# Layer norm statistics computed on ScalarE by its accumulator, and the values' second part taken by VectorE from the PSUM bank

### What is the reference?

```python
def _layernorm(x, axis=-1, eps=1e-05):
    m = jnp.mean(x, axis=axis, keepdims=True)
    v = jnp.var(x, axis=axis, keepdims=True)
    return (x - m) / jnp.sqrt(v + eps)

def _L0_attn_ref(x, Wq, Wk, Wv, Wo, Wf1, Wf2, Wg1, Wg2, norm_weight):   # x: 2 x 4096 x 256, 16 heads of 16
    q, k = silu(x @ Wq), silu(x @ Wk)
    v = x @ Wv
    f = sigmoid(x @ Wf1 @ Wf2)
    # along the 4096 tokens, for each head: S = f * S + k (outer) v ;  o = q @ S
    g = sigmoid(x @ Wg1 @ Wg2)
    og = rms_norm(o * g) * norm_weight
    return og @ Wo

x = x + _L0_attn_ref(_layernorm(x), ...)
x = x + _L0_ffn_ref(_layernorm(x), ...)
```

### What was edited?

The mean and variance of both layer norms were made on VectorE by `bn_stats` and `bn_aggr` (8 and 8 instructions a step), and GpSimd added epsilon, took the power -0.5 and made minus mean times rstd. Now ScalarE makes the sum in a pass of `Copy` with the accumulator, the mean from it, the sum of squares in a pass of `Square`, and adds epsilon; GpSimd only takes the power; ScalarE makes the bias of the normalisation. On ScalarE's list the first norm's statistics of step n+2 stand ahead of the second `forget` of step n, and those of the second norm of step n-1 right behind it, ahead of the evacuations of the query. The values' rest `v_r` (value minus its bf16 part) was made by GpSimd from `v_f` at units 13 and 14; VectorE now makes it from the PSUM bank at units 11 and 13, and TensorE waits for it before it writes that bank again.

```diff
             def head_rstd(n):
                 pool.wait_ge(s_var, n + 1)
-                nc.gpsimd.tensor_tensor(veps[:], mv[:, :, 1], eps4[:], ALU.add)
-                pool.drain()
-                nc.gpsimd.tensor_tensor(rstd[:], veps[:], mhalf[:], ALU.pow)
-                pool.drain()
-                nc.gpsimd.tensor_tensor(mr[:], mv[:, :, 0], rstd[:], ALU.mult)
-                pool.drain()
-                nc.gpsimd.tensor_tensor(nmr[:], zero[:], mr[:], ALU.subtract).then_inc(s_rstd, 1)
+                nc.gpsimd.tensor_tensor(rstd[:], veps[:], mhalf[:], ALU.pow).then_inc(s_rstd, 1)
...
-            def rest(n, g):
-                pool.wait_ge(s_ppfree, n * PP_STEPS + 3 + g)
-                nc.gpsimd.tensor_tensor(v_r[:, g, :], v_f[:, g, :], v_p[:, 0, g, :], ALU.subtract).then_inc(s_vr, 1)
...
-                    if tail and u == 21:
+                    if tail and u == 24:
                         tail_rstd(n - 1)
...
+            def head_stats(n):
+                if not none_before(n):
+                    act.wait_ge(s_ppfull, (n - 1) * PP_STEPS + 2)
+                    act.wait_ge(s_nmr, n)
+                act.wait_ge(s_xin, n * 16 + 16)
+                for s in range(SUB):
+                    i = nc.scalar.activation(xn[:, s, :], x_in[:, s, :], ACT.Copy, scale=-1.0 / E, accum_out=less[:, s:s + 1])
+                i.then_inc(s_less, 1)
+                act.wait_ge(s_less, n + 1)
+                nc.scalar.activation(shift[:], less[:], ACT.Copy, scale=E ** -0.5).then_inc(s_shift, 1)
+                act.wait_ge(s_shift, n + 1)
+                for s in range(SUB):
+                    i = nc.scalar.activation(xn[:, s, :], x_in[:, s, :], ACT.Square, bias=shift[:, s:s + 1], scale=E ** -0.5,
+                                             accum_out=var[:, s:s + 1])
+                i.then_inc(s_sum, 1)
+                act.wait_ge(s_sum, n + 1)
+                nc.scalar.activation(veps[:], var[:], ACT.Identity, bias=eps[:, 0:1]).then_inc(s_var, 1)
...
             def head_norm(n):
                 act.wait_ge(s_rstd, n + 1)
-                if not none_before(n):
-                    act.wait_ge(s_ppfull, (n - 1) * PP_STEPS + 2)
+                for s in range(SUB):
+                    i = nc.scalar.activation(nmr[:, s:s + 1], less[:, s:s + 1], ACT.Copy, scale=rstd[:, s:s + 1])
+                i.then_inc(s_nmr, 1)
+                act.wait_ge(s_nmr, n + 1)
...
-            def during(n, b, tail, head):
+            def during(n, b, tail, head, ahead):
...
                 if head:
                     values(n + 1, 1 - b)
                     second_part(n + 1)
+                if ahead:
+                    head_stats(n + 2)
                 forget(n, b, 1)
+                if tail:
+                    tail_stats(n - 1)
                 if head:
                     query(n + 1, 1 - b, 0)
                     query(n + 1, 1 - b, 1)
-                if tail:
-                    tail_norm(n - 1)
                 tail_sq(n, 0)
                 if head:
                     keys(n + 1, 1 - b, 0)
                 if tail:
+                    tail_norm(n - 1)
+                if head:
+                    keys(n + 1, 1 - b, 1)
+                if tail:
                     tail_x2t(n - 1)
                 if head:
-                    keys(n + 1, 1 - b, 1)
                     gates(n + 1, 1 - b)
                     forget(n + 1, 1 - b, 0)
...
             turned(0, 0)
+            head_stats(1)
             values(0, 0)
...
             tail_rms(2 * STEPS - 1)
+            tail_stats(2 * STEPS - 1)
             tail_norm(2 * STEPS - 1)
...
-            def head_stats(n, half):
-                if half == 0:
-                    dve.wait_ge(s_xin, n * 16 + 16)
-                for s in (2 * half, 2 * half + 1):
-                    nc.vector.bn_stats(st[:, s, :], x_in[:, s, :])
...
+            def head_rest(n, b, g):
+                dve.wait_ge(s_ppfree, n * PP_STEPS + 3 + g)
+                nc.vector.scalar_tensor_tensor(v_r[:, g, :], pp[(b * PP_STEPS + 2 + g) % 2][:], w_scl[:, 4:5], v_p[:, 0, g, :],
+                                               ALU.mult, ALU.subtract).then_inc(s_vr, 1)
...
-                    if head and u == 0:
-                        head_var(n + 1)
...
+                    if head and u in (11, 13):
+                        head_rest(n + 1, 1 - b, (u - 11) // 2)
...
-                    if tail and u in (17, 18):
-                        tail_x1(n - 1, u - 17)
-                    if tail and u in (19, 20):
-                        tail_stats(n - 1, u - 19)
-                    if tail and u == 21:
-                        tail_var(n - 1)
+                    if tail and u in (16, 17):
+                        tail_x1(n - 1, u - 16)
                     if u == 20:
                         tail_gate(n, b, 0)
-                    if stats and u in (29, 31):
-                        head_stats(n + 2, (u - 29) // 2)
-                    if tail and u in (27, 28):
-                        tail_low(n - 1, u - 27)
+                    if tail and u in (29, 30):
+                        tail_low(n - 1, u - 29)
...
                 elif step < 9:
+                    if step in (4, 5) and 0 in halves:
+                        pe.wait_ge(s_vr, n * EG + step - 3)
...
-                        if u in (25, 26):
-                            tail_x2t(n - 1, u - 25)
+                        if u in (27, 28):
+                            tail_x2t(n - 1, u - 27)
...
-                        if u in (12, 17):
-                            head(n + 1, 1 - b, 4, ((u - 12) // 5,))
+                        if u in (13, 17):
+                            head(n + 1, 1 - b, 4, ((u - 13) // 4,))
```

More of the change, by code:

```diff
@@ L116, in attention @@
         mhalf = sb("mhalf", [P, SUB])
-        eps4 = sb("eps4", [P, SUB])
         x_in = sb("x_in", [P, SUB, E])
         x_res = sb("x_res", [P, SUB, E])
-        st = sb("st", [P, SUB, 6])
-        mv = sb("mv", [P, SUB, 2])
+        less = sb("less", [P, SUB])
+        shift = sb("lshift", [P, SUB])
+        var = sb("lvar", [P, SUB])
         veps = sb("veps", [P, SUB])
         rstd = sb("rstd", [P, SUB])
-        mr = sb("mr", [P, SUB])
         nmr = sb("nmr", [P, SUB])
-        zero = sb("zero", [P, SUB])
         xn = sb("xn", [P, SUB, E])
@@ L145, in attention @@
         x1 = sb("x1", [P, SUB, E])
-        st2 = sb("st2", [P, SUB, 6])
-        mv2 = sb("mv2", [P, SUB, 2])
+        less2 = sb("less2", [P, SUB])
+        shift2 = sb("lshift2", [P, SUB])
+        var2 = sb("lvar2", [P, SUB])
         veps2 = sb("veps2", [P, SUB])
         rstd2 = sb("rstd2", [P, SUB])
-        mr2 = sb("mr2", [P, SUB])
         nmr2 = sb("nmr2", [P, SUB])
@@ L164, in attention @@
         s_xres = sem("s_xres")
+        s_less = sem("s_less")
+        s_shift = sem("s_shift")
+        s_sum = sem("s_sum")
+        s_nmr = sem("s_nmr")
+        s_less2 = sem("s_less2")
+        s_shift2 = sem("s_shift2")
+        s_sum2 = sem("s_sum2")
+        s_nmr2 = sem("s_nmr2")
         s_var = sem("s_var")
@@ L342, in _ @@
             nc.gpsimd.memset(mhalf[:], -0.5)
-            nc.gpsimd.memset(eps4[:], LN_EPS)
             nc.gpsimd.memset(eps[:], LN_EPS)
-            nc.gpsimd.memset(zero[:], 0.0)
             nc.gpsimd.memset(ones4[:], 1.0)
@@ L355, in head_rstd @@
                 pool.wait_ge(s_var, n + 1)
-                nc.gpsimd.tensor_tensor(veps[:], mv[:, :, 1], eps4[:], ALU.add)
-                pool.drain()
-                nc.gpsimd.tensor_tensor(rstd[:], veps[:], mhalf[:], ALU.pow)
-                pool.drain()
-                nc.gpsimd.tensor_tensor(mr[:], mv[:, :, 0], rstd[:], ALU.mult)
-                pool.drain()
-                nc.gpsimd.tensor_tensor(nmr[:], zero[:], mr[:], ALU.subtract).then_inc(s_rstd, 1)
+                nc.gpsimd.tensor_tensor(rstd[:], veps[:], mhalf[:], ALU.pow).then_inc(s_rstd, 1)
             def tail_rstd(n):
                 pool.wait_ge(s_var2, n + 1)
[L366 to L372, removed]
-            def rest(n, g):
-                pool.wait_ge(s_ppfree, n * PP_STEPS + 3 + g)
-                nc.gpsimd.tensor_tensor(v_r[:, g, :], v_f[:, g, :], v_p[:, 0, g, :], ALU.subtract).then_inc(s_vr, 1)
+                nc.gpsimd.tensor_tensor(rstd2[:], veps2[:], mhalf[:], ALU.pow).then_inc(s_rstd2, 1)
             def third_part(n, g):
@@ L409, in heavy @@
                         head_rstd(n + 1)
-                    if head and u in (13, 14):
-                        rest(n + 1, u - 13)
                     if head and u in (18, 19):
                         third_part(n + 1, u - 18)
-                    if tail and u == 21:
+                    if tail and u == 24:
                         tail_rstd(n - 1)
             head_rstd(0)
-            for g in range(EG):
-                rest(0, g)
             for g in range(EG):
@@ new lines, in tail_stats @@
+            def tail_stats(n):
+                if not none_before(n):
```

(38 more changed lines are left out.)

### What did one profiled run look like?

One profiled execution on the slowest core, in us unless ns is written; L12 is line 12 of the kernel. 1 busy time (PEld: TensorE's weight loads), 2 busy tenths in 40 slices (PEclk: granted clock), 3 DMA queues, 4 the chain that ended last, 5 costly groups with the idle time before them and its releaser, 6 DMA issues.

```text
span 3186.1 us, 104568 instructions
## 1 busy us (share of the span) xinstructions
PE 2895.5 (91%) x39299; PEld 2090.5 (66%) x39299; DVE 2756.3 (87%) x8365; ACT 1724.1 (54%) x2869; POOL 1950.9 (61%) x2324
## 2 busy tenths in 40 slices
PE   5788888888888757499999999999999999999999
PEld 2343444343444336288888888888888888888888
DVE  4888898889898845599999999999999999999996
ACT  3333343333343222276777676776677677767664
POOL 4998999989999820255555555555545555555554
PEclk8899999989999876699999999999999999999999
DMA  4233332333232221000000000000000000000000
GB/s 150 89 100 102 91 95 87 97 103 102 91 95 81 90 65 53 17 15 23 23 23 18 21 22 23 17 21 23 23 21 18 22 23 23 18 21 22 23 15 16
DMA packets 118569, 157.74 MB, mean 50 GB/s; under 512 B 15168, under 2 KB 82656, under 8 KB 117568
## 3 DMA queue, kind: packets, MB, share of 16 engines
q1 hardware_dynamic: 118208, 152.10, 15.6%
HBM read 105.92 MB, written 33.55 MB: 44 GB/s over the span
## 4 chain that ended last, share of the span: by engine, by line
PE 55%; DVE 2%; issue 1%; POOL 0%; DVEq 0%; POOLq 0%; ACT 0%
PE ps_h L1678 7%; PE ps_a L1692 7%; PE ps_o L1703 7%; PE ps_o L1704 7%; PE ps_o L1705 7%; PE ps_h L1680 7%; PE ps_h L1679 7%; PE ps_s L1657 5%; PE ps_s L1654 1%; DVE i L1754 0%; DVE stage L1825 0%; DVE uh L1812 0%; DVEq L1816 0%; PE ps_s L1666 0%; DVE vl L1815 0%
## 5 line engine op out<-in xcount | busy, mean ns | idle before, releaser
L1491 POOL TENSOR_TENSOR gp<-stage,gp 128x512 f16<-128x512 f32 x512 | 594.1, 1161 | 883.4 <-DVE uh L1812 515.9
L1678 PE MATMUL ps_h<-ext,down_t 128*128 128x128 f16 x4096 | 715.7, 220 | 0.5 <-ACT stage L1577 0.5
L1679 PE MATMUL ps_h<-ext,down_t 128*128 128x128 f16 x4096 | 714.2, 219 | 0.0
L1680 PE MATMUL ps_h<-ext,down_t 128*128 128x128 f16 x4096 | 714.1, 219 | 0.0
L404 POOL TENSOR_TENSOR prod<-state,q_s 128x512 f32<-128x512 f32 x512 | 644.2, 1271 | 88.9 <-DVE state L708 86.8
L873 PE MATMUL o_ps<-prod,red 128*128 128x512 f32 x1024 | 563.9, 635 | 106.9 <-DVE og L638 105.0
L1577 ACT ACTIVATE stage<-ps_h,scl 128x512 f32<-128x512 f32 x512 | 351.1, 686 | 495.8 <-PE ps_h L1680 485.7
L1703 PE MATMUL ps_o<-up_s,gp 128*128 128x256 f16 x2048 | 558.5, 273 | 5.6 <-POOL gp L1491 3.6
L1704 PE MATMUL ps_o<-up_s,gp 128*128 128x256 f16 x2048 | 558.5, 273 | 0.0
L1705 PE MATMUL ps_o<-up_s,gp 128*128 128x256 f16 x2048 | 558.5, 273 | 0.0
L708 DVE TENSOR_TENSOR_SCAN state<-fb,carry,kv 128x512 f32<-128x512 f32 x320 | 401.5, 1269 | 48.4 <-POOL prod L404 34.8
(11 more groups left out here) (225 smaller groups left out, 5411.0 us busy)
## 6 DMA issues: line engine op xcount, KB each, us to landing
v_d<-v_dram SPq DMA_DIRECT2D x192, 256.0 KB
v_s<-v_p SPq DMA_DIRECT2D x192, 64.0 KB, 2.0
x_in<-in_L_attn_x SPq DMA_DIRECT2D x16, 512.0 KB, 3.9
v_dram<-v_f SPq DMA_DIRECT2D x16, 512.0 KB, 3.1
x_res<-in_L_attn_x SPq DMA_DIRECT2D x16, 512.0 KB, 6.3
x2t_dram<-x2t SPq DMA_DIRECT2D x16, 512.0 KB, 3.6
x_dram<-x SPq DMA_DIRECT2D x16, 512.0 KB, 4.4
exs<-x2t_dram SPq DMA_DIRECT2D x64, 128.0 KB, 2.0
```

What stands on the lines that cost most here:

```text
L1491: nc.gpsimd.tensor_tensor(gp[i][:, 1, :, ts], gh[i][:, j], gp[i][:, 0, :, ts], ALU.subtract).then_inc(s_gl, 1)
L1678: nc.tensor.matmul(out_k, down_t[:, 0, c, l, :], xt[i][:, 0, c, :], start=c == 0, stop=False)
L1679: nc.tensor.matmul(out_k, down_t[:, 0, c, l, :], xt[i][:, 1, c, :], start=False, stop=False)
L1680: last = nc.tensor.matmul(out_k, down_t[:, 1, c, l, :], xt[i][:, 0, c, :], start=False, stop=c == EG - 1)
```

### What were the times without the change?

| | us |
|---|---|
| median of 3 runs | 3185.77 (3185.33 to 3185.87) |
| the profiled execution: its own time, its span | 3189.09, 3186.1 |
| one step of the attention (the gate's product at 602.32 to the one at 670.36) | 68.0 |
| busy in the 200 us from 600: TensorE, VectorE, ScalarE, GpSimd | 175.6, 177.1, 73.9, 181.6 |

### What happened to the run time?

Slower: a run takes 6.1% more time than it did.

The changed kernel takes 3377.79 us (median of 4 runs, 3376.01 to 3386.24) against 3185.63 us of the kernel before (4 runs): a ratio of 1.0608, 95% interval 1.059 to 1.0627. It is slower by 192 us, about three times the 60 us that were forecast. Its profiled execution has a span of 3375.8 us.

The account below looks back on a forecast made before the run. No engine is full; VectorE's recurrence, with two gaps of about 3 us, sets the step. Terms +6.1, -1.5, +1.0, -1.7 give +3.9 us, 55 in 14 steps; with +9 and -3 at the ends, +61: 3246 us, range 3206 to 3276.

Parts of the forecast that it names:

- The statistics ahead of the forget factors' copy: On ScalarE ahead of unit 16's scan: eight passes (4.2 us) plus small instructions, waits and accumulator reads, 5.8 us a step.
- TensorE's wait for VectorE's rest of the values: At unit 13, TensorE held until VectorE's rest is done: some 0.3 us more, within the +6.1 us at the forget.
- The second norm's statistics on VectorE ahead of the gate at unit 20, now gone: VectorE no longer makes the statistics that stood ahead of the gate: -1.5 us a step.
- The query's evacuation behind the second norm's statistics: On ScalarE, the query's evacuation, and with it TensorE's next bank, comes after the second norm's statistics: +1.0 us a step.
- The end of the step: Start and end of the step together: no aggregation, no head statistics, an earlier normalisation, -1.7 us a step.
- The ends: Outside the 14 steps: filling the pipeline and its last tail cost some 9 us; the last two steps give back 3.
- The rival: Scan 16 not bound by ScalarE, statistics fit its idle time, VectorE's 2.5 us shortens 16 steps: 3146 us; faster 0.10.

Follow-up runs that it names:

- the moved places alone: Kernel before, bn_stats kept, with only the second norm's power at unit 24, normalisation behind the first key evacuation, transposes at 27 and 28, low parts at 29 and 30: 3329.77 us.

### Why the direction was right and the size was not

**What the slowdown is.** The step of the attention was to grow by 3.9 us and went from 68.26 to 81.92 us, by 13.7. The largest part is a late input of TensorE: GpSimd's power of the second layer norm was moved from unit 21 to unit 24, while TensorE's transposes, which need it, stand at unit 27. TensorE stood still there for 5.45 us a step and then ran on at half clock (a granted clock of 0.50). With the power alone put back to unit 21 the kernel took 3248.11 us instead of 3377.79; with the moved places alone, in the kernel before, it took 3329.77 us instead of 3186.86. The smaller part is ScalarE's copy of the forget factors for units 16 to 31, which had to wait 4.28 us behind the new statistics in ScalarE's list; with it put first the kernel took 3283.24 us. With both places put back (both repairs, below) it took 3180.65 us against 3185.99, and a step was as long as before.

**The statistics ahead of the forget factors' copy (forecast +5.8 us): mechanism right, size 4.28 us.** The prediction read the gap ahead of unit 16's scan as a wait for ScalarE, though the row named GpSimd, because the scan began 0.13 us after the copy ended. That held: in the changed kernel the row names ScalarE, and the gap went from 3.17 to 7.45 us. I took 5.8 us for the statistics; they are 4.28: the eight passes, which start 0.40 us apart with `Copy` and 0.50 with `Square`, reads of the accumulator included, come to 3.6 us, and all else to 0.7 us where I had allowed 1.6. For the pass of `Copy`, the Trainium skill, page "VectorE: DVE Perf Modes", section on the TRN2 errata, has 224 cycles and one per element for ScalarE between SBUF and SBUF: 480 cycles at 1.2 GHz, an estimate of 400 ns. The trace agrees (404 and 405 ns) for `Copy`; `Square` with a bias from a tile took 497 ns, and there the measurement decides.

**TensorE's wait for VectorE's rest of the values (forecast +0.3 us): too small.** TensorE waits 1.30 us for it at unit 13, and had no slack there in the kernel before (24.54 us busy of 24.77), so it comes through: the low projection, and with it the copy of the forget factors, was 1.59 us later. With both repairs and the rest back on GpSimd a step was 1.74 us shorter than with both repairs alone. The two errors, 1.5 us too much and 1.3 too little, cancelled by luck, and the stretch up to unit 16 came out at +5.85 us against +6.1.

**The second norm's statistics on VectorE ahead of the gate at unit 20, now gone (forecast -1.5 us): right.** The stretch from unit 16's scan to the gate went from 10.09 to 8.41 us.

**The query's evacuation behind the second norm's statistics (forecast +1.0 us): did not happen.** The stretch from the gate to unit 23's product got shorter, 7.26 to 5.85 us, and TensorE has no wait for ScalarE in it: in the step looked at, TensorE's idle time ahead of the gate's release was two pieces of some 4.4 us with a matmul between them and not one of 6.31, and it was back at the full clock after 3 us instead of some 6.

**The end of the step (forecast -1.7 us, with its start): this is the step that failed; the stretch from unit 23's product to the next gate cost 8 and 14 us by turns.** The prediction counted what VectorE no longer has to do there and never followed the chain of the second layer norm through its new places: statistics, power at 24, normalisation, transposes at 27. The rows were at hand. In the kernel before, ScalarE's wait for GpSimd ahead of this normalisation was already 104.3 us in nine steps, 11.6 us each: the power came last in that chain. How much room it had is in the same trace; GpSimd, ScalarE and TensorE, timelines of the kernel before:

```profile
641.96 1.01 POOL L368 TENSOR_TENSOR rstd<-veps,mhalf 128x4 f32<-128x4 f32 x1
...
648.86 3.73 POOL L404 TENSOR_TENSOR prod<-state,q_s 128x512 f32<-128x512 f32 x3
```

```profile
643.69 2.07 ACT L453 ACTIVATE x<-x,nmr,rstd 128x256 f32<-128x256 f32 x4 [11.59 <-POOL nmr L372]
```

```profile
646.74 0.60 PE L848 MATMUL pm<-ident,x 128*128 128x128 f32 x4
...
648.69 1.02 PE L873 MATMUL o_ps<-prod,red 128*128 128x512 f32 x2
```

The normalisation ended at 645.76, only 0.98 us ahead of the transposes at 646.74. The product of unit 24, the first of the three at 648.86, ended at about 650.1, 8.4 us after that of unit 21 (641.66), some 2 us of them the norm's own arithmetic, since VectorE's gap ahead of unit 23 lies between. But TensorE is at its unit 27 already at 648.69: its list sums each product six units later than it stands in GpSimd's, here that of unit 21. So the power would come some 6 us later, the transposes 2, and the room is 1: an estimate from these rows of a wait of at least 3 us. Measured, the power started 11.64 us after the gate instead of 4.78 us, and the wait was 5.45 us. With the power alone back at unit 21 it started 6.73 us after the gate, and the wait was gone.

TensorE had no room for a wait either (23.96 us busy of 25.92). And the credit itself was wrong: with both repairs the stretch is 25.77 us in the step compared, 0.15 less, and 26.6 us in the mean of four steps, against 26.1 before, though VectorE has 1.3 us less work in it. VectorE then waits for TensorE; that TensorE alone sets the length is not shown, as GpSimd is busy for 24.69 us of it.

**The clock.** The prediction had no term for it. In the stretch from unit 23's product to the next gate the mean granted clock was 1.00 before, 0.74 and 0.90 by turns after, 0.90 to 0.94 with the moved places alone in the kernel before (0.74 and 0.75 in two steps of nine), and 1.00 with both repairs, or 0.94 in one step of four. The Trainium skill, page "TensorE: Matmul & The Clock Gate", section on what is actually happening, tells that a clock gate lets TensorE run at 1.2 GHz when it has been idle and at 2.4 GHz when busy. The trace agrees on the fall in TensorE's wait, where four transposes went from 0.60 to 1.12 us at a granted clock of 0.50. It does not agree on the second fall, in every second step, some 3 us after the clock had come back: TensorE had been busy throughout, and a pair of matmuls went from 1.12 to 2.07 us; there the measurement decides. Why it comes the runs do not settle. With the forget factors' copy put first alone, it was in none of six steps; with the power at unit 21 alone, it was still there in one step of four (0.88 in the stretch, 29.15 us instead of 25.8), with no wait of TensorE ahead of it; with the moved places alone, in two steps of nine. So it needs neither the late copy nor the late power.

**The ends.** Filling the pipeline and the last tail were to cost some 9 us: the filling cost 5.0 (the second gate at 127.13 against 122.10) and what follows the last gate 2.7. The last two steps were to give back 3 us and cost 8.6 (136.90 against 128.29 us from the gate two steps from the end to the last), since the late power acts in them too (TensorE's wait of some 5 us comes there as well).

**The rival** (the statistics fit in ScalarE's idle time, and VectorE's 2.5 us less a step give 3146 us) was wrong for the change as made, and half right for the idea: VectorE's work fell by 1.6 us a step (60.58 to 58.94 us busy, with both repairs), and with the copy of the forget factors first, the power at 21 and the rest on GpSimd, the kernel takes 3161.4 us, 0.8% less than before.

### What carries over to other kernels?

A piece of work that moves between in-order lists has to be followed to its last consumer: for every link, ask at which time its place in its own list comes, and whether the consumer gets there first. Unit numbers of two lists can't be compared: here GpSimd's unit 24 came later than TensorE's unit 27. An engine that is idle for half of the time is no free place; what stands behind the new work in its list pays for all of it, here 4.28 us because one copy stood behind and not ahead. And time taken off one engine was worth nothing in a stretch in which others were as full: look at the busy times of that stretch, not of the kernel, before counting it.

### What did the runs show of the hardware that was not expected?

Reading ScalarE's accumulator shows as an instruction of 187 ns but costs little in the list: each pass of `Copy` with its read starts 0.40 us after the one before, which is the duration of the pass alone.

One misplaced instruction of 1.01 us cost 130 us in all: 5.45 us of TensorE's waiting in each step, and more through the clock. This windows row is the fourth stretch, from unit 23's product to the next gate, of the changed kernel with the power at unit 21, in a step in which the clock stays at 1.00:

```profile
682.76:708.55 25.79, 23.98 (x80) 11.25 (x79) 23.81 (x29) 12.28 (x26) 25.23 (x22) 1.00 0.37 113
```

The stretch is 25.79 us instead of 39.98 or 33.93. TensorE has the same 80 or so matmuls in it, busy for 23.98 us at the full clock and for 33.33 us where the mean clock is 0.74.

The granted clock also fell to half with TensorE busy and no wait ahead of it. In the changed kernel with the power at unit 21, one step in four had it at 0.88 in the mean of this stretch, which took 29.15 us, and matmuls that had taken 1.12 us a pair took 2.07 us.
